# A decoder layer on one core: query and key parts go to the attention stacks without a DRAM buffer

## The edit

The DRAM buffer `qks_d`, its stores and their semaphores go. Each self attention batch is spread by 18 transfers straight from the part buffer on chip into the stacks, nine for queries and nine for keys, each of 128 pieces of 512 bytes. There are eight part buffers, so none is used twice. To make room, context rows keep a ring of four buffers, and rows 4 to 7 are loaded only when the transposes of the batch four earlier are done; the order on SyncE becomes rows 0 to 3, bias rows of buffer 0, rows 4, small weights, rows 5, spread of batch 0, rows 6 and 7, then bias rows and spreads of batches 1 and 2. The constant rows of the cross key stacks (`load_plain`) are loaded in batches 3, 4 and 6 instead of 3, 4 and 5.

```diff
--- before.py
+++ after.py
@@ -59,9 +59,7 @@
 N_BY_DIM = 4
 N_RAW = 7
 W_BUFS = 8
-N_QK_STORES = 2
-PART_BUFS = 5
-N_STACK = TERMS + PARTS
+C_BUFS = 4
 N_CONST = 3
 PADE = 32
 
@@ -71,6 +69,7 @@
 
     def __init__(self, name, nk, masked):
         self.name, self.nk, self.masked = name, nk, masked
+        self.n_stack = 2 * TERMS if masked else TERMS + PARTS
         self.nkt = nk // P
 
 
@@ -123,7 +122,6 @@
             return nc.dram_tensor(name, shape, dt, kind="Internal").ap()
 
 
-        qks_d = dram("qks_d", [B, 2, PARTS, P, S], BF16)
         kc_d = dram("kc_d", [B, PARTS, P, SC], BF16)
         qc_d = dram("qc_d", [B, PARTS, P, S], BF16)
         wt_d = dram("wt_d", [NBLK, ER, BLK])
@@ -184,17 +182,21 @@
 
 
         prep_region = sb("prep_region", [P, (B - 2) * PARTS * SC // 2])
-        prep, prep_early, prep_kc = Carve(prep_region), Carve(p_region), Carve(kc_region)
-        x_in = [prep_kc(NQT * D).rearrange("p (n d) -> p n d", n=NQT) for _ in range(B)]
-        c_in = [prep_kc(NCT * D).rearrange("p (n d) -> p n d", n=NCT) for _ in range(B)]
+        prep, prep_early = Carve(prep_region), Carve(p_region)
         x_t = [prep_early(S) for _ in range(2)]
         c_t = [prep_early(SC) for _ in range(2)]
         qk_rest = [prep_early(2 * S) for _ in range(2)]
         kc_rest = [prep_early(SC) for _ in range(2)]
         w_qkv, w_q, w_k = prep_early(3 * D), prep_early(D), prep_early(D)
-        qk_parts = [prep_kc(PARTS * S).bitcast(BF16).rearrange("p (a t) -> p a t", a=PARTS) for _ in range(PART_BUFS)]
+        third = kc_region.shape[1] // NBUF
+        prep_by_buffer = [Carve(kc_region[:, n * third:(n + 1) * third]) for n in range(NBUF)]
+        x_in = [prep_by_buffer[2](NQT * D).rearrange("p (n d) -> p n d", n=NQT) for _ in range(B)]
+        c_ring = [prep_by_buffer[2](NCT * D).rearrange("p (n d) -> p n d", n=NCT) for _ in range(C_BUFS)]
+        c_in = [c_ring[b % C_BUFS] for b in range(B)]
+        qk_parts = [prep_by_buffer[0 if b in (2, 3, 4) else 1](PARTS * S).bitcast(BF16).rearrange("p (a t) -> p a t", a=PARTS)
+                    for b in range(B)]
         kc_parts = [carve(PARTS * SC // 2).bitcast(BF16).rearrange("p (a t) -> p a t", a=PARTS)
-                    for carve in (B - 2) * (prep,) + 2 * (prep_kc,)]
+                    for carve in (B - 2) * (prep,) + 2 * (prep_by_buffer[0],)]
         assert prep_early.at <= 2 * G * (CROSS.width - SELF.width)
 
         buffer_of = lambda region, n: region[:, n * region.shape[1] // NBUF:(n + 1) * region.shape[1] // NBUF]
@@ -279,7 +281,6 @@
         qk_read, ck_read, v_read, cv_read = sem("qk_read"), sem("ck_read"), sem("v_read"), sem("cv_read")
         qk_high, qk_low, qk_split = sem("qk_high"), sem("qk_low"), sem("qk_split")
         ck_high, ck_low, ck_split = sem("ck_high"), sem("ck_low"), sem("ck_split")
-        qk_stored = [sem(f"qk_stored{n}") for n in range(PART_BUFS)]
         kc_stored = sem("kc_stored")
 
         class AttnSems:
@@ -413,14 +414,16 @@
             def load_rows(b):
 
                 sp.dma_start(x_in[b], x_rows[b]).then_inc(in_loaded[b], 16)
+                after(sp, c_turned, b + 1 - C_BUFS)
                 sp.dma_start(c_in[b], c_rows[b]).then_inc(in_loaded[b], 16)
 
-            def store_qk(b):
-
-                sp.wait_ge(qk_split, b + 1)
-                for k in range(2):
-                    sp.dma_start(qks_d[b, k].rearrange("a p t -> p a t"), qk_parts[b % PART_BUFS][:, :, k * S:(k + 1) * S])\
-                        .then_inc(qk_stored[b % PART_BUFS], 16)
+            def spread_parts(x, side):
+
+                stack = ks_stack if side else q_stack
+                for t in range(TERMS):
+                    part = t % PARTS if side else t // PARTS
+                    sp.dma_start(stack[t * HD:(t + 1) * HD, x.n], qk_parts[x.b][:, part, side * S:(side + 1) * S])\
+                        .then_inc(sems["self"].loaded[x.n], 16)
 
             def store_kc(b):
                 sp.wait_ge(ck_split, b + 1)
@@ -450,38 +453,35 @@
                     rows = dst[i * PARTS * HD:(i + 1) * PARTS * HD].rearrange("r h t -> r (h t)")
                     sp.dma_start(rows, parts_d[b].rearrange("a (d h) t -> (a d) (h t)", d=HD)).then_inc(s, 16)
 
-            def load_self(b, n):
-                s = sems["self"]
-
-                sp.wait_ge(qk_stored[b % PART_BUFS], 16 * N_QK_STORES * (b // PART_BUFS + 1))
-                spread_queries(q_stack[:, n], qks_d[:, 0], b, s.loaded[n], range(TERMS))
-                spread_keys(ks_stack[:, n], qks_d[:, 1], b, s.loaded[n])
+            def load_self(b):
+
+                sp.wait_ge(qk_split, b + 1)
+                spread_parts(Batch(SELF, b), 0)
+                spread_parts(Batch(SELF, b), 1)
                 load_resid(Batch(SELF, b))
 
             def load_keys(x):
 
                 s = sems[x.kind.name]
                 if x.kind.masked:
-                    sp.wait_ge(qk_stored[x.b % PART_BUFS], 16 * N_QK_STORES * (x.b // PART_BUFS + 1))
-                if x.kind.masked or x.b >= NBUF:
-                    after(sp, s.s2_full, x.kind.nb2 * (x.b - 2))
-                if x.kind.masked:
-                    spread_keys(ks_stack[:, x.n], qks_d[:, 1], x.b, s.loaded[x.n])
+                    sp.wait_ge(s.s2_full, x.kind.nb2 * (x.b - 2))
+                    spread_parts(x, 1)
                 else:
+                    if x.b >= NBUF:
+                        sp.wait_ge(s.s2_full, x.kind.nb2 * (x.b - 2))
                     spread_keys(kc_stack[:, x.n], kc_d, x.b, s.loaded[x.n])
 
-            def load_queries(x, terms):
+            def load_queries(x):
 
                 s = sems[x.kind.name]
                 if x.kind.masked:
-                    after(sp, s.s2_full, SELF.nb2 * (x.b - 2))
-                    spread_queries(q_stack[:, x.n], qks_d[:, 0], x.b, s.loaded[x.n], terms)
+                    spread_parts(x, 0)
                 else:
                     if x.b < NBUF:
                         sp.wait_ge(sems["self"].s2_full, SELF.nb2 * (B + x.b - NBUF + 1))
                     after(sp, s.s2_full, CROSS.nb2 * (x.b - 2))
                     sp.wait_ge(sems["self"].qc_stored, 16 * (x.b + 1))
-                    spread_queries(q_stack[:, x.n], qc_d, x.b, s.loaded[x.n], terms)
+                    spread_queries(q_stack[:, x.n], qc_d, x.b, s.loaded[x.n], range(TERMS))
 
             def load_resid(x):
 
@@ -542,15 +542,20 @@
                 if gone and gone.kind.masked:
                     store_query(gone)
                 if i and far:
-                    load_queries(far, range(TERMS))
+                    load_queries(far)
                 for b in {0: (6, 7, 0, 1), 1: (2, 3), 2: (4, 5)}.get(i, ()):
                     store_kc(b)
-                if NBUF <= i < 2 * NBUF:
-                    if i == NBUF:
-                        sp.wait_ge(kc_stored, 16 * B)
-                        for n in range(PART_BUFS):
-                            sp.wait_ge(qk_stored[n], 16 * N_QK_STORES * len(range(n, B, PART_BUFS)))
-                    load_plain((B + i - NBUF) % NBUF)
+                if i == 3:
+                    sp.wait_ge(kc_stored, 16 * B)
+                    load_plain(2)
+                elif i == 4:
+                    for x in (Batch(SELF, 2), Batch(SELF, 3), Batch(SELF, 4)):
+                        sp.wait_ge(sems["self"].loaded[x.n], (x.uses + 1) * 16 * SELF.n_stack)
+                    load_plain(0)
+                elif i == 6:
+                    for x in (Batch(SELF, 5), Batch(SELF, 6), Batch(SELF, 7)):
+                        sp.wait_ge(sems["self"].loaded[x.n], (x.uses + 1) * 16 * SELF.n_stack)
+                    load_plain(1)
                 if i == B - 2:
                     load_ffn_small()
                 if i == 2 * B - 2:
@@ -566,22 +571,19 @@
                     store_rows(fin)
 
             sp.dma_start(ident[:], a["ident"]).then_inc(id_loaded, 16)
-            for b in range(B):
+            for b in range(C_BUFS):
                 load_rows(b)
-                if b == 3:
-                    load_alibi(0)
+            load_alibi(0)
+            load_rows(C_BUFS)
             for dst, src in laters:
                 sp.dma_start(dst, src).then_inc(w_loaded, 16)
-            for b in range(B):
-                store_qk(b)
-                if b == 1:
-                    load_self(0, 0)
-                elif b == 3:
-                    load_alibi(1)
-                elif b == 5:
-                    load_self(1, 1)
-            load_alibi(2)
-            load_self(2, 2)
+            load_rows(C_BUFS + 1)
+            load_self(0)
+            load_rows(C_BUFS + 2)
+            load_rows(C_BUFS + 3)
+            for b in range(1, NBUF):
+                load_alibi(b)
+                load_self(b)
 
             order = [Batch(k, b) for k in (SELF, CROSS) for b in range(B)]
             for i in range(2 * B):
@@ -716,7 +718,7 @@
```

(9 more changed lines are left out.)

## The program it belongs to

```python
# x (8, 256, 128), ctx (8, 512, 128), 16 heads of 8
def self_attn(x):
    q, k, v = split(x @ W_qkv)                       # per head
    a = einsum('bhqd,bhkd->bhqk', q, k) * scale + alibi_bias   # -inf above the diagonal
    return merge(softmax(a) @ v) @ W_out
def cross_attn(x, c):
    q, k, v = x @ Wq + bq, c @ Wk + bk, c @ Wv + bv
    return merge(softmax(q @ k.T / sqrt(8)) @ v) @ Wo + bo
x = layernorm(x + self_attn(x))
x = layernorm(x + cross_attn(x, ctx))
x = layernorm(x + experts(x))                        # top 6 of 40, 32 with weights, 8 pass x through
```

## Baseline

| what | value |
|---|---|
| time, median of three runs | 578.59 us (578.11 to 578.61) |
| profiled execution: its own time | 579.05 us |
| profiled execution: span of the trace | 577.2 us |
| busy in the span: TensorE, VectorE, ScalarE, GpSimd | 92%, 75%, 57%, 28% |
| chain that ended last: TensorE, issue, VectorE, DMA | 48%, 32%, 7%, 3% |
| SyncE's DMA queue: packets, MB, share of 16 engines | 50178, 66.09, 46.3% |
| stores of parts to DRAM (`qks_d`): transfers, KB each, median us to landing | 16, 192, 7.3 |
| spreads of queries and keys from `qks_d`: transfers, KB each | 72 of 64, 24 of 192 |

### Profiler output for the unedited kernel

How to read it: one execution, slowest core, us unless ns; L and a number is a source line. 1 busy time by engine, 2 the same in 40 slices (tenths; PEclk the granted TensorE clock), 3 DMA queues, 4 the chain that set the end, 5 groups by cost and what they waited for, 6 DMA issues and landing times.

```text
span 577.2 us, 11793 instructions
## 1 busy us (share of the span) xinstructions
PE 530.9 (92%) x4097; PEld 302.9 (52%) x4097; DVE 434.0 (75%) x1268; ACT 327.9 (57%) x665; POOL 163.0 (28%) x331
## 2 busy tenths in 40 slices
PE   4977799999989999999999999989999999999993
PEld 3864566766655555545455554654444444444441
DVE  2778678888889878888888888564596686696754
ACT  3652557777767787777778787873522422422220
POOL 3554446666655333131222213100000000000000
PEclk9995989999999999999999999999999999999997
DMA  8898856777765251623334295006306305305300
GB/s 191 220 194 172 209 182 166 152 187 174 167 146 121 64 125 41 120 61 86 86 66 106 40 158 127 9 15 198 105 5 200 112 17 177 110 28 168 133 15 18
DMA packets 51502, 67.44 MB, mean 117 GB/s; under 512 B 6450, under 2 KB 39386, under 8 KB 48730
## 3 DMA queue, kind: packets, MB, share of 16 engines
q1 hardware_dynamic: 50178, 66.09, 46.3%
q10 hardware_dynamic: 1264, 0.59, 0.4%
HBM read 55.39 MB, written 11.27 MB: 115 GB/s over the span
## 4 chain that ended last, share of the span: by engine, by line
PE 48%; issue 32%; DVE 7%; SPq 4%; ACT 3%; POOL 3%; DMA 3%; POOLq 0%; DVEq 0%; ACTq 0%
PE banks L854 14%; PE banks L816 12%; PE banks L833 11%; DMA qks_d<-kc_region 3%; DVE row_max L1368 2%; ACT p_region L1160 2%; PE banks L836 2%; PE banks L872 1%; PE banks L865 1%; PE banks L883 1%; SPq L574 1%; DVE banks L1363 1%; PE banks L1048 1%; PE banks L895 1%; POOL ln_rstd L656 1%
## 5 line engine op out<-in xcount | busy, mean ns | idle before, releaser
L1160 ACT ACTIVATE p_region<-banks 128x512 f32<-128x512 f32 (+1 forms) x384 | 197.0, 564 | 65.7 <-PE banks L833 31.8
L1368 DVE TENSOR_REDUCE row_max<-banks 128x1 f32<-128x512 f32 x256 | 158.3, 682 | 22.3 <-PE banks L816 22.2
L816 PE MATMUL banks<-kc_region,q_region 96*128 96x512 bf16 x256 | 97.5, 382 | 6.4 <-DVE row_max L1368 5.4
L833 PE MATMUL banks<-q_region,kc_region 128*128 128x256 bf16 x512 | 96.2, 272 | 0.8 <-ACT p_region L1160 0.5
L1363 DVE CUSTOM_DVE_ANT_0 banks<-banks,mask_qk 128x256 f32<-128x256 f32 (+1 forms) x256 | 83.2, 391 | 17.0 <-PE banks L816 16.6
L1262 ACT ACTIVATE kc_region<-banks 128x512 f32<-128x512 f32 x64 | 38.2, 597 | 101.4 <-PE banks L1048 100.8
L1556 DVE TENSOR_TENSOR kc_region<-kc_region,banks 128x512 f32<-128x512 f32 x64 | 44.0, 687 | 43.2 <-PE banks L1053 29.8
L854 PE MATMUL banks<-p_region,v_cross 128*18 128x256 f32 x1024 | 67.6, 382 | 0.0
L833 PEld LDWEIGHTS banks<-q_region,kc_region 128*128 128x128 bf16 x512 | 48.7, 98 | 34.1 <-ACT p_region L1160 5.6
L1036 PE MATMUL banks<-kc_region,ks_region 128*128 128x512 f32 x128 | 65.3, 593 | 0.0
L816 PE MATMUL banks<-ks_region,q_region 96*128 96x256 bf16 (+1 forms) x256 | 44.9, 263 | 12.9 <-issue 9.1
(11 more groups left out here) (157 smaller groups left out, 783.7 us busy)
## 6 DMA issues: line engine op xcount, KB each, us to landing
kc_region<-wt_d SPq DMA_DIRECT2D x128, 128.0 KB, 2.9
kc_region<-kc_d SPq DMA_DIRECT2D x24, 384.0 KB
q_region<-qks_d SPq DMA_DIRECT2D x72, 64.0 KB
ks_region<-qks_d SPq DMA_DIRECT2D x24, 192.0 KB
q_region<-qc_d SPq DMA_DIRECT2D x72, 64.0 KB
qks_d<-kc_region SPq DMA_DIRECT2D x16, 192.0 KB, 7.3
kc_region<-in_k_plain SPq DMA_DIRECT2D x3, 896.0 KB
kc_d<-prep_region SPq DMA_DIRECT2D x6, 384.0 KB, 8.0
```

The costliest lines, as they stand in the source:

```text
L816: mm = nc.tensor.matmul(bank[:, at:at + keys], q_stack[0:KMAX, n, h, j * P:(j + 1) * P], k_stack[0:KMAX, n, h, k0:k0 + keys], start=True, ...
L833: mm = nc.tensor.matmul(bank[:, at:at + qs], k_stack[:, n, h, kt * P:(kt + 1) * P], q_stack[:, n, h, 0:qs], start=True, stop=not k.masked)
L1160: nc.scalar.activation(probs[k.name][:, g % 2, h % G, at:at + size], pass2_bank(x, fill)[:, 0:size], ACT.Exp).then_inc(s.p_ready, 1)
L1368: red = nc.vector.tensor_reduce(row_max[:, j, h:h + 1], pass1_bank(x, fill)[:, at:at + keys], AX_X, ALU.max, negate=True)
```

## Forecast, written ahead of the run

Most of the span was taken as untouched TensorE work, with removable idle in the first 75 us: 578.6 - 3.1 - 4.3 - 2 + 3, some 572 us, plus 1 us for late mask rows, gives 573.0 us, range 567.5 to 580.

## Measured

Run time went up by 1.7%.

The changed kernel takes 588.96 us (median of four runs, 584.63 to 589.45), the kernel before 578.35 us beside it: a ratio of 1.0171, 95% interval 1.0129 to 1.0213. It is some 10 us slower; 573.0 us had been forecast. So what follows goes by medians, by ratios with their intervals, and by instructions that can be matched between traces.

The account below looks back on a forecast made before the run.

Parts of the forecast that it names:

- the 3.1 us wait of ScalarE for a part buffer: Last projection copy, inside the 4.56 us gap before the first pass 1; predicted to go, counted as -3.1 us.
- the 4.3 us wait for the stacks of batch 2: TensorE's wait for a spread issued only from 55.81 us; predicted to go, spreads landing before 60 us, -4.3 us.
- some 2 us of low clock: Clock of 0.50 from 70 to 75 us, behind the idle stretch at batch 2; predicted to go, about -2 us.
- the rows of batch 6, asked for behind the first spread: Predicted to land near 32 us, behind batch 0's eighteen spreads, while TensorE wants batch 6 at 29.12 us; +3 us.
- the first gain: The 3.1 us from ScalarE's part-buffer wait before the first pass 1, predicted to be cancelled by a 3 us loss.
- 0.42 us to issue: Predicted issue time of a 128-piece transfer on SyncE; eighteen take about 7.6 us, from 16 to 24 us.
- the way to slower: 512-byte pieces cost the queues more; five later self batches each wait some 2.5 us, near 583 us; slower chance 0.14.
- the constant rows loaded one batch later: Called the last mask rows in the prediction; their loading one batch later was put at 1 us of added time.

## Review

### Why the prediction was wrong

The main cause of the 10 us is the order on the one issuing queue. The rows of batch 6 were put behind the 18 on-chip spreads of batch 0, which held that queue for 12.2 us; TensorE waited 7.5 us for them and then ran at half clock. With these rows asked for first, and nothing else altered, the kernel took 580.67 us in place of 588.96 us. The second cause is that the on-chip spread of a batch takes longer than its load from DRAM: for batches 3 to 7, 15 to 21 us from the first issue to the last update of the stacks' semaphore with the rows first, against 12 to 16 us in the kernel before, while TensorE takes up a batch every 15 us or so. It cost a 5.8 us wait for the stacks of batch 5, and once the rows came in time it took back the whole gain at batches 4 to 7; with half of its transfers left out as well (the stacks then keep older rows) the kernel took 571.41 us.

The account, from how far each TensorE instruction is shifted against the same one of the kernel before (us, one profiled execution each):

| from, to (time in the kernel after) | shift at the end | change |
|---|---|---|
| start; first transposes sooner | -0.6 | -0.6 |
| wait for the rows of batch 6 (36.4) | +7.3 | +7.9 |
| half clock behind it (to 42.0) | +10.1 | +2.8 |
| rest of the preparation, to the first pass 1 (52.5) | +7.9 | -2.1 |
| first pass 1 to head 4 of batch 0 (63.3) | +6.9 | -1.0 |
| no wait for batch 2 (74.6) | +2.6 | -4.3 |
| no half clock behind it (77.4) | +0.8 | -1.8 |
| wait for batch 5 (125.6) | +6.7 | +5.9 |
| half clock behind it (130.2) | +8.6 | +1.8 |
| to the end | +10.3 | +1.7 |

About 1.6 us of the last line comes between 390 and 398 us, a stretch of lower clock (granted 0.82 from 390 to 396 us, where the kernel before had 1.00) behind the same 2.1 us wait in both kernels. Whether it belongs to the change is open: four of the five further kernels measured here have such a stretch behind that wait, also the fastest of them, and the fifth has none.

Point by point:

- That the 3.1 us wait of ScalarE for a part buffer would go: the wait is gone, but it was worth less than its length. The gap ahead of the first pass 1 fell from 4.56 to 2.33 us, so 2.2 us came free.
- That the 4.3 us wait for the stacks of batch 2 would go, and some 2 us of low clock with it: right in size, 4.3 and 1.8 us, but partly by luck. The stacks were complete at 63.64 us and not before 60, and TensorE, late by 7 us, came for them at 74.6 us. With the rows first it came at 64.8 us, only 1.5 us after the stacks.
- That the rows of batch 6, asked for behind the first spread, would land near 32 us and cost 3 us, just cancelling the first gain: this is the step that failed. Two sizes in it were wrong. A spread was put at 0.42 us to issue and took 0.613 us at least; 18 took 12.2 us instead of 7.6, so the rows were asked for at 28 us and not 24. The row behind the 0.42 us was misread, too: it is a load of 128 KB in pieces of 512 bytes, so 256 pieces and not 128. And the half clock behind so long a wait, 2.8 us, was not counted at all. The landing was about right: 8.1 us passed from the issue of the last context load to its use, where some 8 us had been put. The term was +3 and measured 7.9 + 2.8 = 10.7 us.
- That spreads of 512-byte pieces might cost the later batches their stacks: it was named as the way to slower, with 2.5 us at each of five batches and 14%. The sum itself had no term for it. It happened at one batch, with 5.9 us for the wait and 1.8 us of clock. At the other batches TensorE came late enough for the stacks, because of the first loss; asked for 10 us sooner, four batches waited. With 10.7 us in place of 3 and these 7.7 us added, the forecast of 573.0 us would have been 588.4 us; 588.96 us were measured.
- That the constant rows loaded one batch later would cost 1 us: no wait for them shows in the kernel after, which is late for other reasons. In the kernel with the rows first and half of the spread left out, which comes to cross attention soonest, TensorE waits 2.2 us for them, where the kernel before waits 0.8 us for VectorE.

Two causes covered each other here. Taking one away (rows first: 580.67 us; batches 3 to 7 through DRAM again: 581.74 us) brought the kernel near the 578 us of before. Taking both away through DRAM gave 579.38 us, but there the stores delayed the stacks of batch 3 by 4.2 us. Only with the rows first and half of the spread left out did the gain that the forecast had counted on appear, at 571.41 us.

The Trainium skill, "DMA: Bandwidth & Descriptors", section "Why a DMA increments its semaphore by 16 and not by 1", says that a transfer runs on the largest number of engines, up to 16, that divides the slowest dimension of both sides; eight destination partitions would mean eight engines. It also says that, for a transfer issued by SyncE, each engine used posts one update and the issuer makes up the rest at once. The trace agrees: the 18 spreads of a batch bring 162 updates to the stacks' semaphore, nine for each, which fits eight engines and one update by the issuer. The old query spread wrote eight partitions as well, so this cannot be the difference between the two by itself.

### What to carry to other kernels

Removing a round trip through DRAM pays only if the direct road is no slower per batch: price the transfer by a row of its own shape, issue time included, since a load of twice as many pieces of the same length, but to another destination, was a third too cheap here (0.42 us for 0.613 us). When one queue issues everything, a long run of transfers delays all that stands behind it in the program, so put loads with a near deadline ahead of it. And when a stage starts sooner, its later deadlines come sooner too: check that the supply of every following batch keeps that pace.

### What the runs showed of the hardware that was not expected

- The issue of a 64 KB transfer between partitions on chip took 613 ns at the shortest and at the median, alike for 128 pieces of 512 bytes and 64 pieces of 1,024 bytes. The same 64 KB from DRAM rows took 296 ns at the median, and a load of 256 pieces of 512 bytes from DRAM to 128 partitions 0.42 us.
- The pace of these spreads was not constant: 104 to 108 GB/s in stretches of mostly spreads, which is what 64 KB every 0.613 us gives, and 83 GB/s in batch 5 (108 to 118 us; 69 to 103 GB/s in windows of 2 us), at an equal or larger share of the DMA engines (0.46 and 0.67 against 0.69). TensorE, VectorE and ScalarE were about as busy at 98 us, where it was fast, as at 112 us, where it was slow. No run tells what made it slow.
- A wait of 2.1 us ahead of the experts cost one execution a stretch of half clock and another none (granted 0.82 and 1.00 over 6 us).
